# New total orders for both phases of a scan-and-attention megakernel, a new PSUM bank table, and more buffers in the scan phase

## Chip, core and metric

The kernel runs on one core of a Trainium2 chip. The metric is the time of one execution in device microseconds (us). The engines are named as the profile names them: PE is TensorE, DVE is VectorE, ACT is ScalarE, POOL is GpSimd, and SP is the engine that queues the DMAs.

## What is computed

The input is 16 sequences of 512 tokens with 256 features. A conditioning vector gives scales, shifts and gates. Cut to what matters:

```
h = layernorm(x) * (1 + ca) + sa
x = x + ga * mixer(h)          # phase 1, the scan phase
h = layernorm(x) * (1 + cb) + sb
x = x + gb * stack(h)          # phase 2, two layers

mixer(h):  xs, z = split(h @ W_in.T);  B, C = xs @ W_B.T, xs @ W_C.T
           dt = softplus(xs @ W_dt.T + b_dt)
           state[d, n] = exp(dt * A) * state[d, n] + dt * xs * B[n]   # over 512 tokens, d < 512, n < 16
           y = sum_n state * C[n] + xs * D;   return (y * silu(z)) @ W_out.T * sigmoid(gate)

layer(x):  q, k, v = split(shift(x) @ wqkv);  q, k = rotary(l2norm(q)), rotary(l2norm(k))
           x = x + local_attention(q, k, v, window 128) @ wo
           a, g = split(layernorm(shift(x)) @ w1 + b1)
           return x + (a * gelu(g)) @ w2 + b2
```

## The kernel before, in words

The two phases run one after the other. Each is a software pipeline over its sequences: 16 in the scan phase, and 32 in the second (two layers of 16). One turn of a pipeline is called a pass here. In each pass, every engine does its share of up to three neighbouring sequences.

**What sets the order.** Each phase has one string that lists all steps of a pass (`MIXER_ORDER`, `ORDER`). Each engine runs through the string and does the steps that it has a part in, so the string sets the order of every engine apart; how steps of different engines stand to each other in it decides nothing, for only semaphores tie the engines together. A step is `name:number`, and a `+` or `-` shifts it by one sequence. An engine does its steps strictly in that order: a step that waits holds up all behind it.

**Scan phase.** The 512 channels times 16 states of a sequence are cut into 32 units of 128 channels and 2 states, so a unit is a tile of 128x1024. For a unit: `bcast` (PE, L565) spreads two rows of B into one of two PSUM slots; `mul` (DVE, L737) multiplies them with dt*x; `decay` (ACT, L684) makes exp(dt*A); `scan` (DVE, L755) runs the recurrence; `cmul` (POOL, L813) multiplies with wide rows of C that a DMA has brought; `sum` (PE, L573) adds the result to `y_sum`. For ten of the 32 units, POOL makes the product (L806) and ACT writes the decay into the PSUM slot. `bcast` of a unit waits for the scan of the unit two before it, which held the same slot. `gate` (DVE, L761) closes a half of the channels and waits for that half's last sums. At L779 (`xn2`) the layer norm of the result is finished, once a sequence.

**Second phase.** For a window w of 128 tokens: `pq`, `pk`, `v` (PE, L1296) project; `psq` (ACT, L1459) squares q and k, `pss` (DVE, L1669, L1673) sums the squares, `prate` (ACT, L1466 and L1468) makes the rates, `pnorm` (DVE, L1680) scales; `score` (PE), `mask` (DVE, L1728), `exp` (ACT, L1506, eight heads), `rate` (DVE, L1745), `pn` (POOL, L1628), `pt` (PE, L1357: turned probabilities) and `att` follow. The feed-forward part of the sequence before runs among them. `hns` (DVE, L1652) cuts the normalised input in two parts for the fast matmul. Then, for a hidden chunk m from 0 to 5: `ga:m` (PE, L1407) fills bank g*m* and, for m under 5, bank a*m*; `gelu:m` (ACT, L1557) empties g*m*; `gated:m` (DVE, L1802) empties a*m*; `hh:m` (ACT, L1571) and `hl:m` (POOL, L1635) cut the product, and `wd:m` (PE, L1428) projects it down. At L1774 (`sqs`), once a sequence, the squares of the layer norm are added.

`BANK_OF` names one of eight PSUM banks for every use. PE waits before it fills a bank until the use of that bank that stands ahead of it in the order has been emptied:

```python
for back, held in ((0, self.uses[:n]), (-1, self.uses), (-2, self.uses)):
    found = [use for use in held if use[1] == bank and self.happens(use, s - lead + back + use[2])]
    if found:
        name, _, before, _, _, released, k = found[-1]
        eng.wait_ge(released.sem, released.at(...))
```

gelu and exp need different function tables on ACT. After the last gelu ahead of a step that needs the other table, the kernel loads that table (L1560); a load ahead of a gelu shows as L1557.

Of the kernel before, what the change touches and what calls it, by code (L numbers as in the profile page):

```python
# [139 lines left out]
sum-:5 bcast-:10 sum-:6 mul-:12 mul-:13 xload:0 bcast-:11 scan-:12 cload-:13 cload-:14 cload-:15 scan-:13 cload:0  # L140
cload:1 bload:6 sum-:7 cmul-:10 cload:2 mul-:14 sum-:8 cload:3 decay-:18 bcmid-:0 xs-:0 cmul-:11 cmul-:12 cmul-:13
cmul-:14 xscopy-:3 cload:4 decay-:19 cload:5 bcast-:12 sum-:9 decay-:20 xs-:1 xs-:2 decay-:21 mul-:15 scan-:14
scan-:15 mul-:16 cload:6 scan-:16 bload:9 mul-:17 bcast-:13 bcrest-:0 decay-:22 cmul-:15 mul-:18 soft-:0 scan-:17
decay-:23 bcast-:14 bcast-:15 mul-:19 cload:7 cload:8 gate-:0 bclow-:0 gate-:1 cmul-:16 cmul-:17 decay-:24 zcopy-:0
cmul-:18 cmul-:19 cmul-:20 decay-:25 sum-:10 zcopy-:1 cstore:0 sum-:11 bc-:0 bcast-:16 scan-:18 zcopy-:2 decay-:26
decay-:27 cload:9 sum-:12 zcopy-:3 decay-:28 bload:12 scan-:19 bcast-:17 cload:10 decay-:29 cmul-:21 sum-:13 mul-:20
mul-:21 soft-:1 scan-:20 xs-:3 sum-:14 bcast-:18 scan-:21 decay-:30 mul-:22 mul-:23 sum-:15 mul-:24 mul-:25 dt-:0
cmul-:22 decay-:31 scan-:22 bcast-:19 bcast-:20 decay:0 skip-:1 scan-:23 decay:1 stat:0 cload:11 bcast-:21
scan-:24 sum-:16 sum-:17 cmul-:23 bcast-:22 sum-:18 bcast-:23 decay:2 sum-:19 scan-:25 decay:3 cmul-:24 sum-:20
# [5 lines left out]
mul:3 mul:4 res:0 sum-:30 mod:0 cmul:0 scan:4 sum-:31 skip:0 decay:10 out:0 bcast:3 res:1 cmul:1 bcast:4 mul:5 out:1
dtadd-:1 sum:0 bcast:5 up:0 cmul:2 scan:5 xT:0 bcast:6 mod:1 cen2:0 decay:11 up:1 cmul:3 cmul:4 mean2:0 decay:12 mul:6
sum:1 cmul:5 mul:7 scan:6 bcast:7 mul:8 scan:7 xn2:0 decay:13 bload+:4 scan:8 xscopy:0 sum:2 decay:14 decay:15
decay:16 xscopy:1 h2:0 scan:9 mul:9 xscopy:2 bcast:8 cmul:6 var2:0 bccopy:0 mul:10 xT:1 hcut:0 mul:11 cmul:7 cmul:8
sum:3 cmul:9 sum:4 hcut:1 scan:10 scan:11 bcast:9 hT:0 decay:17 bcup:0 hT:1
# [675 lines left out]
pq:2 ga:0 pn:2.0 pss:2 ga:1 ptc:1 pn:2.1 hh:0 gated:1 gelu:1 prate:2 hl:0 pnorm:2 ga:2 ga:3 exp:3 gelu:2 pt:2.0 prot:2
gated:2 pk:3 gated:3 hh:1 gated:4 ga:4 padd:2 hh:2 rate:3 pt:2.1 wd:0 x1load:0 gelu:3 gelu:4 hh:3 gelu:5 gated:5 ga:5
ptc:2 ptr:2 pss:3 outstore:0 psq:3 pq:3 wd:1 pt:2.2 hl:1 wd:2 hh:4 prate:3 pnorm:3 hl:2 hl:3 pn:3.0 hh:5 hl:4 pt:2.3
wd:3 pt:3.0 wd:4 hl:5 vc:3 pn:3.1 pt:3.1 fin:0 fin:1 wd:5 pt:3.2 prot:3 sum:0 sum:1 turnc:0 padd:3 pt:3.3 turnc:1
onorm:2 ptc:3 v:3 store:0 att:2 turn:0 turn:1 onorm:3
# [1198 lines left out]
```

## Time and profile before

| | us |
|---|---|
| median of 3 runs | 4316.37 (4315.1 to 4318.74) |
| the profiled execution, its own time | 4316.54 |
| its span, first to last instruction | 4314.5 |
| one pass of the scan phase, most passes | 106.3 |
| one pass of the second phase, first layer | 74.35 |
| one pass of the second phase, second layer | 75.4 |
| PE, DVE, POOL busy share of the span | 94%, 85%, 61% |

The profiled execution is a separate run; its time is within 0.2 us of the median. The scan phase ends near 1790 us and the second phase is in its rhythm from about 1950 us. The span is nearly all made of passes, so it is read pass by pass: which engine has no idle time in one, and what it waits for where it has some.

### The profile page before, as it was taken

How to read it: one execution, taken by the hardware profiler on the slowest of the kernel's cores; microseconds unless marked ns; L12 is line 12 of the kernel's file. 1: busy time of each engine (PE TensorE's matmuls, PEld its weight loads, DVE VectorE, ACT ScalarE, POOL GpSimd, SP SyncE). 2: the span in 40 equal slices, each digit the busy share in tenths (PEclk: the TensorE clock that was granted, in tenths of full speed). 3: DMA queues.
4: the chain of work that ended last, by engine and by line, in shares of the span. 5: the costliest groups of instructions: out<-in, count | busy, mean ns of one | idle time of the engine just before them, and what ended most of it. 6: DMA issues, size and time to landing. Idle time of an engine off the chain costs nothing.

```text
span 4314.5 us, 60081 instructions
## 1 busy us (share of the span) xinstructions
...
## 2 busy tenths in 40 slices
...
GB/s 96 108 118 121 123 120 118 118 118 119 122 118 118 121 121 112 144 78 35 16 27 19 26 21 25 21 17 63 29 68 21 35 26 27 33 25 35 20 30 25
DMA packets 118499, 295.02 MB, mean 68 GB/s; under 512 B 21208, under 2 KB 43664, under 8 KB 118192
## 3 DMA queue, kind: packets, MB, share of 16 engines
...
q8 instruction: 160, 2.62, 0.3%
...
## 4 chain that ended last, share of the span: by engine, by line
PE 34%; DVE 14%; issue 4%; ACT 4%; DMA 1%; SPq 0%; POOL 0%; DVEq 0%; ACTq 0%
PE b_bank L1407 12%; PE b_bank L1428 6%; PE b_bank L1296 5%; PE b_bank L1357 3%; PE b_bank L1373 3%; PE b_bank L1286 3%; ACT b_scores L1506 2%; DVE b_scores L1728 2%; DVE b_qk L1680 2%; DVE b_qk_rate L1669 2%; PE b_bank L1326 1%; PE b_bank L1346 1%; DVE b_qk_rot L1695 1%; DVE b_qk_rot L1701 1%; DVE b_xc L1785 1%
## 5 line engine op out<-in xcount | busy, mean ns | idle before, releaser
L813 POOL TENSOR_TENSOR a_state<-a_state,a_c_wide 128x1024 f32<-128x1024 f32 x512 | 1196.0, 2369 | 37.4 <-DVE a_state L755 37.4
L1628 POOL TENSOR_TENSOR b_scores<-b_scores,b_row_rate 128x1024 f32<-128x1024 f32 (+1 forms) x256 | 426.5, 1682 | 969.6 <-DVE b_row_rate L1745 969.6
L573 PE MATMUL a_y_sum<-a_state,a_ident 128*128 128x512 f32 x2048 | 942.3, 598 | 0.7 <-POOL a_state L813 0.6
L755 DVE TENSOR_TENSOR_SCAN a_state<-a_decay,a_slot 128x1024 f32<-128x1024 f32 x352 | 788.9, 2271 | 1.9 <-ACT a_decay L684 0.6
L1296 PE MATMUL b_bank<-b_w_qkv,b_hx_part 128*128 128x512 f32 x2304 | 661.7, 426 | 35.2 <-DVE b_w_qkv L1830 16.2
L1506 ACT ACTIVATE b_scores<-b_scores,b_row_bias 128x256 f32<-128x256 f32 (+1 forms) x1024 | 478.0, 469 | 269.9 <-DVE b_row_bias L1734 269.9
L573 PEld LDWEIGHTS a_y_sum<-a_state,a_ident 128*128 128x128 f32 x2048 | 387.1, 191 | 401.0 <-issue 342.4
L684 ACT ACTIVATE a_decay<-a_dt,a_neg_a 128x512 f32<-128x512 f32 x704 | 458.8, 711 | 164.0 <-DVE a_state L755 163.8
L1407 PE MATMUL b_bank<-b_hn_part,b_w 128*128 128x512 f32 x2112 | 515.4, 399 | 25.6 <-DVE b_hn_part L1652 25.6
L1296 PEld LDWEIGHTS b_bank<-b_w_qkv,b_hx_part 128*128 128x128 f32 x2304 | 424.0, 193 | 157.7 <-issue 48.2
L1601 POOL TENSOR_TENSOR b_by_cos<-b_qk,b_rotary 128x1024 f32<-128x1024 f32 x128 | 336.7, 2631 | 252.0 <-DVE b_qk L1680 249.9
L1407 PEld LDWEIGHTS b_bank<-b_hn_part,b_w 128*128 128x128 f32 x2112 | 397.4, 189 | 134.4 <-DVE b_hn_part L1652 40.8
L737 DVE TENSOR_TENSOR a_slot<-a_u,a_slot 128x1024 f32<-128x1024 f32 x352 | 417.2, 1213 | 24.6 <-PE a_slot L565 24.5
L806 POOL TENSOR_TENSOR a_state<-a_u,a_b_wide 128x1024 f32<-128x1024 f32 x160 | 375.9, 2369 | 27.6 <-PE a_y_sum L573 26.4
L684 ACT ACTIVATE a_slot<-a_dt,a_neg_a 128x512 f32<-128x512 f32 x320 | 208.0, 682 | 273.1 <-DVE a_state L755 272.4
L1635 POOL TENSOR_TENSOR b_h_part<-b_h,b_h_part 128x512 fp32r<-128x512 f32 x160 | 205.2, 1291 | 267.9 <-ACT b_h_part L1571 267.9
L755 DVE TENSOR_TENSOR_SCAN a_state<-a_slot,a_state 128x1024 f32<-128x1024 f32 x160 | 357.9, 2269 | 6.7 <-ACT a_slot L684 6.4
L1728 DVE CUSTOM_DVE_ANT_0 b_scores<-b_bank,b_squares 128x256 f32<-128x256 f32 (+1 forms) x1024 | 337.5, 385 | 3.4 <-issue 3.4
L1428 PE MATMUL b_bank<-b_h_part,b_w 128*128 128x512 f32 x1088 | 296.2, 406 | 0.0
L1802 DVE SCALAR_TENSOR_TENSOR b_h<-b_bank,b_b_1a,b_gelu 128x512 f32<-128x512 f32 x192 | 143.4, 747 | 167.5 <-POOL b_h_part L1635 64.3
L565 PE MATMUL a_slot<-a_bc_parts,a_picks 96*128 96x512 bf16 x704 | 213.4, 386 | 69.0 <-DVE a_state L755 67.6
L1357 PE MATMUL b_bank<-b_squares,b_scores 128*128 128x128 f32 x1792 | 265.2, 277 | 12.3 <-DVE b_qk L1680 7.9
...
## 6 DMA issues: line engine op xcount, KB each, us to landing
a_c_wide<-bc_rows SPq DMA_DIRECT2D x256, 512.0 KB, 3.7
a_b_wide<-bc_rows SPq DMA_DIRECT2D x80, 512.0 KB, 4.8
...
b_x_res<-stack_rows SPq DMA_DIRECT2D x32, 512.0 KB, 3.3
a_xt<-in_L_attn_x SPq DMA_DIRECT2D x16, 512.0 KB, 6.2
x_rows<-a_x_t SPq DMA_DIRECT2D x16, 512.0 KB, 5.3
stack_rows<-a_h_t SPq DMA_DIRECT2D x16, 512.0 KB, 5.3
stack_rows<-b_xc SPq DMA_DIRECT2D x16, 512.0 KB, 2.6
```

Of the source, the lines that this page charges most:

```text
L573: last = nc.tensor.matmul(y_sum[dd][:], ident[:], state[state_ring.slot[q]][:, i, :], start=False, stop=(j == GROUPS - 1 and i == GROUP - 1))
L684: last = nc.scalar.activation(to[:, i, :], dt[slot][:, d, :], ACT.Exp, scale=neg_a[:, d, n:n + 1])
L737: nc.vector.tensor_tensor(slots[q % 2][:], u[slot][:, d, :].unsqueeze(1).to_broadcast([P, GROUP, SEQ]), slots[q % 2][:], ALU.mult).then_in ...
L755: nc.vector.tensor_tensor_scan(flat(h), flat(factor), flat(term), 0.0, ALU.mult, ALU.add).then_inc(scan_done.sem, 1)
L813: nc.gpsimd.tensor_tensor(h[:], h[:], c_wide[c_ring.slot[q // 2]][:], ALU.mult).then_inc(cmul_done.sem, 1)
L1296: last = nc.tensor.matmul(psum.tile(name)[:], x[:, c, w * P:(w + 1) * P].bitcast(F32R), weights[:, c, cols:cols + INNER].bitcast(F32R), st ...
L1357: last = nc.tensor.transpose(psum.tile(name)[:, n * P:(n + 1) * P], scores[w % 2][:, h, blk * WINDOW:(blk + 1) * WINDOW], ident)
L1407: last = nc.tensor.matmul(psum.tile(f"{stem}{m}")[:], weights[:, c, at * P:(at + 1) * P].bitcast(F32R), x[:, c, :].bitcast(F32R), start=(n ...
L1428: last = nc.tensor.matmul(psum.tile(f"wd{m}")[:], weights[:, k, m * P:(m + 1) * P].bitcast(F32R), x[:, held, :].bitcast(F32R), start=(k == ...
L1506: e = nc.scalar.activation(scores[w % 2][:, h, lo:hi], scores[w % 2][:, h, lo:hi], ACT.Exp, bias=row_bias[:, w, h:h + 1], accum_out=row_su ...
L1628: nc.gpsimd.tensor_tensor(probs, probs, row_rate[:, w, at].unsqueeze(2).to_broadcast([P, 4, hi - lo]), ALU.mult)\
L1728: last = nc.vector.tensor_tensor_reduce(out=scores[w % 2][:, head, lo:hi], in0=psum.tile(f"s{w}_{g}_{h}")[:, at + lo:at + hi], in1=mask[:, ...
```

## The change

It replaces the two order strings and the bank table by others with the same steps, and gives the scan phase a fourth decay buffer and a third buffer each for the wide rows of C and of B. No instruction is added or removed, table loads included. The diff, with a line or two of each table:

```diff
-DECAY_SLOTS, STATE_SLOTS, C_SLOTS, B_SLOTS = 3, 6, 2, 2
+DECAY_SLOTS, STATE_SLOTS, C_SLOTS, B_SLOTS = 4, 6, 3, 3
...
 MIXER_ORDER = """
-bcast-:30 scan-:30 bcast-:31 sq2:0 sum-:26 sum-:27 scan-:31 bload+:1 mul:0 sum-:28 decay:7 mul:1 bcast:0 bcast:1
+skip:0 scan:0 mul:1 xcopy:1 out:0 bcast:2 gate-:2 gate-:3 xscopy:0 scan:1 decay:12 bcast:3 cload:10 scan:2 h2store:0
...
 ORDER = """
-att:1 padd:1 mask:3.0 score:3.0 vc:2 hn:0 exp:2 hns:0 gelu:0 score:3.1 onorm:1 psq:2 mask:3.1 ptr:1 gated:0 rate:2
+xn:0 onorm:0 prot:1 onorm:1 padd:1 vc:2 hn:0 gelu:0 x1load:0 pk:2 mask:3.0 pn:2.0 exp:2 att:0 hns:0 att:1 psq:2 ptc:1
...
 BANK_OF = """
-pt2_3:1 g0:4 a0:0 g1:3 a1:2 g2:4 a2:6 g3:0 a3:2 g4:1 a4:3 wd0:4 wd1:5 g5:1 q_t2:2 k_t2:3 q3:0 pt3_0:7 pt3_1:7 pt3_2:0
+pt2_3:2 g0:0 a0:5 g1:0 a1:2 g2:3 a2:5 g3:7 a3:1 g4:0 a4:5 wd0:0 wd1:3 g5:7 q_t2:1 k_t2:4 q3:7 pt3_0:6 pt3_1:0 pt3_2:5
```

In the second phase PE's order around the feed-forward part was ga:0 ga:1 ga:2 ga:3 pt:2.0 pk:3 ga:4, and is ga:0 ga:1 ga:2 ga:3 pt:2.0 ga:4 now, with pk:3 ahead of ga:0. The turned key and query of window 1 (banks k_t1 and q_t1) sit in banks 5 and 3 now, and q of window 2 (q2) in bank 7.

**ACT in the second phase, around the first gelu of a sequence.** Before, from the affine step (L1542) on, a steady pass reads:

```order
L1542 ACTIVATE b_xc<-b_xc,b_ln_b,b_ln_g 128x512 x2
L1506 ACTIVATE b_scores0,b_row_sum<-b_scores0,b_row_bias 128x256 x8
L1557 ACT_TABLE_LOAD
L1557 ACTIVATE b_gelu0<-b_bank4,b_b_1g 128x512
L1459 ACTIVATE b_qk_rot<-b_bank5 128x512
L1459 ACTIVATE b_qk_rot<-b_bank7 128x512
L1474 ACTIVATE b_q_t<-b_bank2 128x4x128
L1571 ACTIVATE b_h2_part0<-b_h2 128x512
L1557 ACTIVATE b_gelu1<-b_bank3,b_b_1g 128x512
L1560 ACT_TABLE_LOAD
L1466 ACTIVATE b_qk_rate<-b_qk_rate 128x16
L1468 ACTIVATE b_qk_rate<-b_qk_rate,b_norm_bias 128x16
```

The same place after the change:

```order
L1542 ACTIVATE b_xc<-b_xc,b_ln_b,b_ln_g 128x512 x2
L1557 ACT_TABLE_LOAD
L1557 ACTIVATE b_gelu0<-b_bank0,b_b_1g 128x512
L1560 ACT_TABLE_LOAD
L1506 ACTIVATE b_scores0,b_row_sum<-b_scores0,b_row_bias 128x256 x8
L1459 ACTIVATE b_qk_rot<-b_bank7 128x512
L1459 ACTIVATE b_qk_rot<-b_bank1 128x512
L1474 ACTIVATE b_q_t<-b_bank3 128x4x128
L1466 ACTIVATE b_qk_rate<-b_qk_rate 128x16
L1468 ACTIVATE b_qk_rate<-b_qk_rate,b_norm_bias 128x16
L1571 ACTIVATE b_h2_part0<-b_h2 128x512
L1506 ACTIVATE b_scores1,b_row_sum<-b_scores1,b_row_bias 128x256 x8
```

The eight exponentials of window 2 (first L1506 row) stood ahead of the first gelu and stand behind it now, with a table load between; the square and rate steps of window 2 and the first `hh` (L1571) come behind them; and the eight exponentials of window 3 (last row) come ahead of the second gelu, which stood third after the first.

**DVE at that place.** Before, behind the last mask of window 3:

```order
L1734 TENSOR_SCALAR b_row_bias<-b_row_max 128x8
L1802 SCALAR_TENSOR_TENSOR b_h2<-b_bank0,b_b_1a,b_gelu0 128x512
L1745 RECIPROCAL b_row_rate<-b_row_sum 128x8
L1669 TENSOR_REDUCE b_qk_rate<-b_qk_rot 128x16
L1673 TENSOR_SCALAR b_qk_rate<-b_qk_rate 128x16
L1708 COPY b_k_t<-b_bank1 128x4x128
L1802 SCALAR_TENSOR_TENSOR b_h2<-b_bank2,b_b_1a,b_gelu1 128x512
L1680 TENSOR_TENSOR b_qk<-b_bank5,b_qk_rate 128x512
```

After the change:

```order
L1734 TENSOR_SCALAR b_row_bias<-b_row_max 128x8
L1745 RECIPROCAL b_row_rate<-b_row_sum 128x8
L1669 TENSOR_REDUCE b_qk_rate<-b_qk_rot 128x16
L1673 TENSOR_SCALAR b_qk_rate<-b_qk_rate 128x16
L1802 SCALAR_TENSOR_TENSOR b_h2<-b_bank5,b_b_1a,b_gelu0 128x512
L1680 TENSOR_TENSOR b_qk<-b_bank7,b_qk_rate 128x512
L1680 TENSOR_TENSOR b_qk<-b_bank1,b_qk_rate 128x512
L1695 TENSOR_TENSOR b_qk_rot<-b_qk,b_rotary 128x16x32 x2
L1802 SCALAR_TENSOR_TENSOR b_h2<-b_bank2,b_b_1a,b_gelu1 128x512
```

The first `gated` (the first L1802 row) stood first and stands behind `rate` and `pss` of window 2 now (L1745, L1669, L1673).

**DVE in the scan phase, where a sequence ends and the next begins.** Before, from the last scan of a sequence:

```order
L755 SCALAR_TENSOR_TENSOR a_state4<-a_decay1,a_slot1 128x1024
L737 TENSOR_TENSOR a_slot0<-a_u1,a_slot0 128x1024
L737 TENSOR_TENSOR a_slot1<-a_u1,a_slot1 128x1024
L761 TENSOR_TENSOR a_u0<-a_y_sum0,a_sz0 128x512
L755 SCALAR_TENSOR_TENSOR a_state0<-a_decay0,a_slot0 128x1024
L761 TENSOR_TENSOR a_u0<-a_y_sum1,a_sz0 128x512
L755 SCALAR_TENSOR_TENSOR a_state1<-a_decay1,a_slot1 128x1024
L755 SCALAR_TENSOR_TENSOR a_state2<-a_slot0,a_state2 128x1024
```

After the change:

```order
L755 SCALAR_TENSOR_TENSOR a_state4<-a_decay2,a_slot1 128x1024
L737 TENSOR_TENSOR a_slot0<-a_u1,a_slot0 128x1024
L755 SCALAR_TENSOR_TENSOR a_state0<-a_decay0,a_slot0 128x1024
L737 TENSOR_TENSOR a_slot1<-a_u1,a_slot1 128x1024
L761 TENSOR_TENSOR a_u0<-a_y_sum0,a_sz0 128x512
L761 TENSOR_TENSOR a_u0<-a_y_sum1,a_sz0 128x512
L755 SCALAR_TENSOR_TENSOR a_state1<-a_decay1,a_slot1 128x1024
L755 SCALAR_TENSOR_TENSOR a_state2<-a_slot0,a_state2 128x1024
```

The gates of the second half (L761) stood on either side of the next sequence's first scan, and both stand behind it and the second product now. On PE there, the order was `bcast:0 bcast:1 sum:29 sum:30 sum:31` (0 and 1 of the next sequence), and is `bcast:0 sum:29 bcast:1 sum:30 sum:31` now. The scans of both sides also use the fourth decay buffer. Elsewhere in that pass, PE takes `z:0 z:1` ahead of `sum:21` and not behind it, and takes `dt:1` out from ahead of `bcast:28` and puts it behind `bcast:31`.

## Rows read from the trace of the kernel before

**Rows 1.** One step of each phase over its steady passes: count, first and last start.
```profile
L779 DVE TENSOR_TENSOR a_xc<-a_xc,a_work x15: 1192/1193/1195, 205.1 to 1696.1; 128x1024 f32<-128x1024 f32 x15
...
L1774 DVE TENSOR_TENSOR b_h<-b_h x14: 709/710/715, 1973.4 to 2939.9; 128x512 f32<-128x512 f32 x14
```

**Rows 2.** Busy time of each engine by window, with granted clock and DMA share.
```profile
core 0: us, PE busy (x) PEld busy (x) DVE busy (x) ACT busy (x) POOL busy (x), PEclk, DMA share, GB/s
499.90:606.20 106.30, 100.17 (x299) 48.79 (x298) 103.66 (x68) 73.68 (x127) 102.80 (x47) 1.00 0.37 121
712.40:819.80 107.40, 101.72 (x299) 49.45 (x298) 103.79 (x68) 74.73 (x131) 102.98 (x47) 0.98 0.37 120
1340.00:1344.40 4.40, 4.40 (x8) 1.92 (x7) 4.40 (x4) 1.29 (x3) 3.66 (x3) 0.61 0.30 113
2267.60:2341.90 74.30, 73.48 (x457) 55.74 (x457) 61.31 (x152) 45.34 (x117) 29.98 (x18) 1.00 0.06 22
```

**Rows 3.** Waits in one scan-phase pass, 499.9 to 606.15: total, times, longest.
```profile
PEld a_slot L565 <- DVE a_state L755: 9.5, 13, 2.1
...
DVE a_u L761 <- PE a_y_sum L573: 3.8, 2, 1.9
...
DVE a_slot L737 <- PE a_slot L565: 0.4, 1, 0.4
DVE a_state L755 <- ACT a_slot L684: 0.3, 1, 0.3
```

**Rows 4.** Timeline of VectorE at the end of that pass.
```profile
596.97 4.46 DVE L755 TENSOR_TENSOR_SCAN a_state<-a_decay,a_slot 128x1024 f32<-128x1024 f32 x2
601.34 2.33 DVE L737 TENSOR_TENSOR a_slot<-a_u,a_slot 128x1024 f32<-128x1024 f32 x2
605.56 0.69 DVE L761 TENSOR_TENSOR a_u<-a_y_sum,a_sz 128x512 f32<-128x512 f32 x1 [1.89 <-PE a_y_sum L573]
```

**Rows 5.** Timeline of TensorE there.
```profile
594.86 0.61 PE L565 MATMUL a_slot<-a_bc_parts,a_picks 96*128 96x512 bf16 x2 [1.57 <-DVE a_state L755]
...
601.48 0.60 PE L565 MATMUL a_slot<-a_bc_parts,a_picks 96*128 96x512 bf16 x2 [0.43 <-DVE a_state L755]
601.92 5.32 PE L573 MATMUL a_y_sum<-a_state,a_ident 128*128 128x512 f32 x12
```

**Rows 6.** The page's row on the DMAs of C: issues, KB each, us to landing.
```profile
a_c_wide<-bc_rows SPq DMA_DIRECT2D x256, 512.0 KB, 3.7
```

**Rows 7.** Timeline of ScalarE in the second phase, start us, us.
```profile
2281.64 0.49 ACT L1506 ACTIVATE b_scores<-b_scores,b_row_bias 128x256 f32<-128x256 f32 x1
...
2285.69 1.28 ACT L1557 ACT_TABLE_LOAD   x1
2286.98 0.69 ACT L1557 ACTIVATE b_gelu<-b_bank,b_b_1g 128x512 f32<-128x512 f32 x1
2287.57 1.08 ACT L1459 ACTIVATE b_qk_rot<-b_bank 128x512 f32<-128x512 f32 x2
...
2289.19 0.63 ACT L1571 ACTIVATE b_h_part<-b_h 128x512 fp32r<-128x512 f32 x1
...
2290.44 1.28 ACT L1560 ACT_TABLE_LOAD   x1
2291.74 0.22 ACT L1466 ACTIVATE b_qk_rate<-b_qk_rate 128x16 f32<-128x16 f32 x1
...
2296.25 1.28 ACT L1557 ACT_TABLE_LOAD   x1
```

**Rows 8.** Timeline of VectorE there.
```profile
2288.40 0.75 DVE L1802 SCALAR_TENSOR_TENSOR b_h<-b_bank,b_b_1a,b_gelu 128x512 f32<-128x512 f32 x1 [1.03 <-PE b_bank L1407]
...
2289.18 1.17 DVE L1669 TENSOR_REDUCE b_qk_rate<-b_qk_rot 128x16 f32<-128x1024 f32 x1
2290.38 0.88 DVE L1673 TENSOR_SCALAR b_qk_rate<-b_qk_rate 128x16 f32<-128x16 f32 x1
```

**Rows 9.** Timeline of TensorE there.
```profile
2285.23 11.47 PE L1407 MATMUL b_bank<-b_hn_part,b_w 128*128 128x512 f32 x48 [0.55 <-DVE b_hn_part L1652]
```

More of the change, by code:

```diff
@@ L139 @@
 MIXER_ORDER = """
[L140 to L149, printed above, removed]
@@ L155 @@
[L155 to L159, printed above, removed]
+scan-:10 scan-:11 cmul-:6 cmul-:7 scan-:12 scan-:13 bcast-:13 bcmid-:0 xT-:1 xs-:0 xscopy-:3 xs-:1 decay-:19 soft-:0
```

48 lines of the change are left out of this document (31 added, 17 removed).

## The prediction

> **What bounds the kernel now.** I read the span pass by pass. The views of one step a sequence give the rhythm: 14 gaps from 205.1 to 1696.1 make 106.5 us a pass in the scan phase, and 13 gaps from 1973.4 to 2939.9 make 74.35 us in the first layer of the second phase [rows 1]. The busy times by window then say who has no room. In a scan-phase pass of 106.3 us, VectorE is busy for 103.66 and GpSimd for 102.80; in a pass of 74.3 us of the second phase, TensorE is busy for 73.48, and nobody else for more than 61.31 [rows 2]. So an order can give back 2.6 us a pass in the first phase (VectorE's idle time), and in the second about 0.9 us of TensorE's idle time plus what hides in stretched rows. It can cost any amount, wherever one of these two is made to wait.
>
> **Scan phase, the gates.** VectorE's idle time stands in three places: 1.89 us before the gate at 605.56, about 0.4 before one product that waits for its `bcast`, and 0.3 before a scan that waits for ScalarE [rows 3, 4]. The gate waits for `sum:30`. TensorE first waited 0.43 us for `bcast:1`, and then ran `sum:29` to `sum:31` in one block of 5.32 us from 601.92, so `sum:30` was done near 605.4 [rows 5]. After the change VectorE does a product (1.15), a scan (2.2) and a product (1.15) behind the last scan, which ended at 601.4 [rows 4]: the gate comes at 605.9. TensorE does `sum:29` ahead of `bcast:1`, while it used to wait for that slot, and has `sum:30` done before 605 and `sum:31` near 606.5, when the second gate comes. Both gates find their sums, and 1.9 us are gained. `z:0` comes a sum earlier (1.7 us), so ScalarE's copy no longer delays the decay that VectorE waited 0.3 for; `dt:1` no longer stands ahead of `bcast:28` and `bcast:29`, which ends the 0.4. `dt:1` (2.8 us by its place in the trace, in the time of two sums) falls behind `bcast:31`, where TensorE had 1.57 and 0.43 us of waits to spare [rows 5]; what it delays is `sum:28`, which nobody wants for some microseconds.
>
> I followed the rest of the pass in the same way, by durations and places. The hidden edits: `hcut` and `xn2` move by a few instructions on VectorE, and `sq2`, `dev2` and `mod` on ScalarE, which has 30 us idle in such a pass [rows 2] as cover. The stores and loads that SP is moved past cost nothing as long as a load of C lands (3.7 us) within the four products of GpSimd, 9.4 us, that lie between the freeing of a buffer and its next use; the third buffer only widens that [rows 6]. If the cover were gone, GpSimd would wait a landing a pass, 3.7 us. The gain is bounded by 0 and 2.6; I take 2.35, since only a small wait (0.1 to 0.3) is left at places that I could follow. 15 gaps between 16 sequences: **-35 us**, bounds 0 and -39.
>
> **Second phase, the first gelu.** Set 0 at the start of `ga:0` on TensorE (2285.23) [rows 9]. Eight halves of `ga` take 11.3 us, so g0 is full at 1.4 and seen at 1.6. In the trace ScalarE had done the exponentials of window 2 before (2281.64 to 2285.69) and was through the gelu 2.4 us after 0 [rows 7]; the first `gated` ended at 3.9 [rows 8]. After the change, each link by its row [rows 7, 8]:
> - gelu 0.69, to 2.3; the table load that is now here 1.28, to 3.6
> - eight exponentials 4.05, to 7.6; the two squares 1.08, to 8.7
> - VectorE, whose `pss` now stands ahead of `gated`: the sum 1.17 and the floor 0.2 (0.88 in the row, stretched under a GpSimd instruction), to 10.0; `gated` 0.75, to 10.7
>
> `gated:0` is what empties bank a0, and the new table gives its bank, 5, to a2. TensorE wants a2 after five halves, at 7.05. It waits until 10.7: **3.65 us**. (g2 waits inside this time already, for the copy of the turned query, which also stands behind the exponentials now.)
>
> The second wait: the first `hh` needs that `gated` and takes 0.63, to 11.4; the exponentials of window 3 are ahead of gelu:1 now, 4.05, to 15.4; the table load 1.28, to 16.7; the gelu 0.69, to 17.4 [rows 7]. Bank 0 of g1 is given to g4. TensorE has done a2, g3, a3 (4.2) and a block of turns (0.35) at 15.3: it waits **2.1 us**, and 0.1 more for `gated:2`, which empties bank 5 for a4. Queued behind on TensorE is the whole rest of the pass. Its own work is the same, so the pass grows by 5.85.
>
> Against it: the 0.55 us wait for the cut of the input ahead of `ga:0` [rows 9] and the rest of the 0.9 idle can go, and two fewer switches between turned blocks and projections, and stretched rows, may give as much again. I take 1.25 back (bounds 0 and 2.5). Net 4.6 us, in the 31 passes that hold both a feed-forward part and the window-2 exponentials of the next sequence: **+143 us**, bounds 104 and 181.
>
> By the Trainium skill (ScalarE: Activation LUTs, What ACT_TABLE_LOAD costs) a table switch costs 1283 ns and a drain of 1380 ns. Here the load at 2290.44 is followed by the next instruction at 2291.74 [rows 7], so no drain shows, and the sum takes 1.28. By the page, two drains would be new in the chain, 2.8 us a pass, and the estimate would be 86 us higher; rival 4 is of that kind.
>
> **The sum.** The profiled execution's own time is 4316.5, and the median of the runs 4316.4, so nothing has to be corrected: 4316.5 - 35 + 143 = **4424 us**. About 0.2% is what a measurement can tell from no change. Start and end of the phases, with no rhythm, I take at 0, within 10 us.
>
> **Rivals.**
> 1. *The main case*, chance 0.78: as above, 4424, alone 4375 to 4475.
> 2. *The clock falls as well*, 0.10. TensorE's granted clock goes to half (1.2 GHz) for short stretches after waits of 1.6 us in some scan-phase passes: in 1340.00 to 1344.40 it is 0.61, that is 3.4 us at half clock, and a pass with such a stretch takes 107.4 instead of 106.3 [rows 2]. If waits of 3.65 us did it in every second-phase pass, and the next wait of 2.1 did not cover it, 1.7 us of work would be lost each time, 53 us in all: 4477. I expect most to be covered, for it comes just before a wait for ScalarE.
>  The Trainium skill (TensorE: Matmul & The Clock Gate, HAM oscillation) says that a kernel whose matmul bursts are parted by long waits pays for warming up at each; by it this rival would be the main case.
> 3. *The order wins*, 0.10. The chain through ScalarE is off TensorE's path. This decides at one point: `gated:0` must end within 7.05 us of the start of `ga:0`, or the waits for hn_cut must have hidden as much before. Then the second phase only gains its 0.9 a pass, 28 us, and the scan phase its 35: 4253. Against it: every link above has a row, and ScalarE and VectorE work in order.
> 4. *A switch of table costs more than its load*, 0.01. If ScalarE stood still after each load for as long again (1.28), two new ones in the chain would make 2.6 us a pass, 79 in all: 4503. No row shows such a stop;
> 5. *Neither phase moves*, 0.01: 4316.
>
> A scan phase that gains nothing lifts case 1 to 4459, and stays in its range. The range 4365 to 4480 leaves out rivals 3 to 5 and the tails of the first two. Faster 0.10, within 0.2% 0.01, slower 0.89.
>
> **What would show it.** The scan phase: 104.1 us a pass, no wait of VectorE for `sum` over 0.3. The second phase: 79 us a pass; TensorE with two waits in L1407, some 3.6 and 2.1 us, for ScalarE or VectorE (L1474, L1802, L1557); TensorE busy near 93% there. The prediction is wrong if L1407 waits nowhere, if the waits differ by over 1.5 us, or if the scan phase doesn't move.

## The result and the profile after

| | us |
|---|---|
| before, median of 4 runs | 4316.7 (4315.1 to 4318.7) |
| after, median of 4 runs | 4415.2 (4413.2 to 4415.6) |
| ratio | 1.0227, 95% interval 1.0209 to 1.0245 |
| profiled execution after, span | 4413.5 |

The kernel is 98.5 us slower. Predicted were 4424, that is 107.5 us slower. The two phases moved in opposite directions. The view of one step by its starts, which answers to [rows 1]:

```profile
L779 DVE TENSOR_TENSOR a_xc<-a_xc,a_work x15: 1206/1206/1208, 206.1 to 1656.8; 128x1024 f32<-128x1024 f32 x15
...
L1774 DVE TENSOR_TENSOR b_h<-b_h x14: 683/684/686, 1931.0 to 2957.4; 128x512 f32<-128x512 f32 x14
```

Fourteen gaps make 103.6 us a pass in the scan phase (106.5 before), and thirteen make 78.95 us in the second phase's first layer (74.35 before). The last `xn2` of all starts at 1749.5, and started at 1792.6: 43.1 us won. The second phase loses 141.9 us from its first `sqs` to its last (2439.8 against 2297.9), the stretch between the two phases is 0.7 us longer, and the end behind the last `sqs` 0.5 shorter. Together they make 99.0 us, the difference of the spans.

The busy times by window, a scan pass and a second-phase pass, answer to [rows 2]:

```profile
core 0: us, PE busy (x) PEld busy (x) DVE busy (x) ACT busy (x) POOL busy (x), PEclk, DMA share, GB/s
481.00:584.70 103.70, 100.13 (x299) 48.93 (x298) 103.36 (x67) 73.62 (x126) 102.76 (x47) 1.00 0.37 123
2418.40:2497.30 78.90, 75.04 (x457) 57.08 (x456) 58.71 (x152) 46.24 (x116) 30.31 (x17) 0.98 0.06 21
2427.40:2430.80 3.40, 3.23 (x8) 2.55 (x9) 3.33 (x6) 2.26 (x9) 1.79 (x2) 0.50 0.00 0
```

VectorE now has 0.3 us to spare in a scan pass, where it had 2.6. TensorE, in the second phase, has 3.9 us of idle time where it had 0.8, and its busy time has grown by 1.6 us though its work is the same: the last row shows 3.4 us, right behind the wait of 3.39 us shown below, in which the granted clock is 0.50, its lower level of 1.2 GHz.

In the scan pass nothing of VectorE's three old waits [rows 3] is left but one of 0.2 (a row of waits reads: who waited for whom, us in total, times, longest):

```profile
DVE a_slot L737 <- PE a_slot L565: 0.2, 1, 0.2
```

In the second phase, the timeline of TensorE around the first linear layer answers to [rows 9]:

```profile
2418.43 5.75 PE L1407 MATMUL b_bank<-b_hn_part,b_w 128*128 128x512 f32 x24
2427.57 7.33 PE L1407 MATMUL b_bank<-b_hn_part,b_w 128*128 128x512 f32 x24 [3.39 <-ACT b_q_t L1474]
2434.74 0.60 PE L1357 MATMUL b_bank<-b_squares,b_scores 128*128 128x128 f32 x4
2435.81 3.10 PE L1407 MATMUL b_bank<-b_hn_part,b_w 128*128 128x512 f32 x12 [0.47 <-ACT b_gelu L1557]
```

The 48 products that ran in one block of 11.47 us (six for each half of a `ga`) are parted after g0, a0, g1 and a1 by 3.39 us. The other 24 take 7.33 us, not 5.75, and then comes a second wait of 0.47. ScalarE in that stretch answers to [rows 7]:

```profile
2420.03 0.69 ACT L1557 ACTIVATE b_gelu<-b_bank,b_b_1g 128x512 f32<-128x512 f32 x1 [6.11 <-PE b_bank L1407]
2420.74 1.28 ACT L1560 ACT_TABLE_LOAD   x1
2422.03 0.51 ACT L1506 ACTIVATE b_scores<-b_scores,b_row_bias 128x256 f32<-128x256 f32 x1
...
2425.98 1.06 ACT L1459 ACTIVATE b_qk_rot<-b_bank 128x512 f32<-128x512 f32 x2
2426.94 0.58 ACT L1474 ACTIVATE b_q_t<-b_bank 128x512 f32<-128x512 f32 x1
2428.53 0.21 ACT L1466 ACTIVATE b_qk_rate<-b_qk_rate 128x16 f32<-128x16 f32 x1 [1.01 <-DVE b_qk_rate L1673]
...
2429.19 0.63 ACT L1571 ACTIVATE b_h_part<-b_h 128x512 fp32r<-128x512 f32 x1
2429.72 0.49 ACT L1506 ACTIVATE b_scores<-b_scores,b_row_bias 128x256 f32<-128x256 f32 x1
```

ScalarE sits idle for 6.11 us, waiting for g0, with the exponentials of window 2 behind the gelu. The copy of the turned query (L1474), which frees bank 3 for g2, ends at 2427.52, and TensorE goes on 0.05 us later. VectorE answers to [rows 8]:

```profile
2427.07 1.22 DVE L1669 TENSOR_REDUCE b_qk_rate<-b_qk_rot 128x16 f32<-128x1024 f32 x1 [0.76 <-ACT b_qk_rot L1459]
2428.32 0.17 DVE L1673 TENSOR_SCALAR b_qk_rate<-b_qk_rate 128x16 f32<-128x16 f32 x1
2428.41 0.75 DVE L1802 SCALAR_TENSOR_TENSOR b_h<-b_bank,b_b_1a,b_gelu 128x512 f32<-128x512 f32 x1
```

The first `gated` ends at 2429.16, that is 10.7 us after the start of `ga:0`, where the prediction's chain had put it.

### The profile page after: what moved, and what is told of

The parts are those of the page before. It is cut to its first block, busy times and chain, and to the rows that moved or that the text cites. A ratio compares the mean times of both kernels' runs of the same rounds, so it can differ in the third digit from the quotient of the medians.

```text
span 4413.5 us, 60079 instructions
## 1 busy us (share of the span) xinstructions
PE 4091.0 (93%) x19614; PEld 2666.1 (60%) x19614; DVE 3594.1 (81%) x5981; ACT 2695.5 (61%) x5767; POOL 2646.5 (60%) x1297
## 4 chain that ended last, share of the span: by engine, by line
PE 47%; ACT 9%; DVE 3%; issue 1%; DMA 0%; POOL 0%; SPq 0%; DVEq 0%
PE b_bank L1296 12%; PE b_bank L1428 6%; PE b_bank L1407 6%; PE b_bank L1286 5%; PE b_bank L1346 5%; PE b_bank L1373 5%; ACT b_scores L1506 4%; PE b_bank L1357 4%; PE b_bank L1326 3%; ACT L1560 1%; ACT b_gelu L1557 1%; DVE b_qk_rate L1669 1%; PE b_bank L1392 1%; ACT b_qk_rot L1459 1%; ACT L1557 1%
## 5 line engine op out<-in xcount | busy, mean ns | idle before, releaser
L1628 POOL TENSOR_TENSOR b_scores<-b_scores,b_row_rate 128x1024 f32<-128x1024 f32 (+1 forms) x256 | 442.8, 1741 | 1094.4 <-DVE b_row_rate L1745 1094.4
L1407 PE MATMUL b_bank<-b_hn_part,b_w 128*128 128x512 f32 x2112 | 569.9, 426 | 129.0 <-ACT b_q_t L1474 101.5
L1296 PE MATMUL b_bank<-b_w_qkv,b_hx_part 128*128 128x512 f32 x2304 | 650.1, 420 | 19.8 <-DVE b_w_qkv L1830 15.9
L1506 ACT ACTIVATE b_scores<-b_scores,b_row_bias 128x256 f32<-128x256 f32 (+1 forms) x1024 | 478.1, 468 | 170.7 <-DVE b_row_bias L1734 170.3
L1407 PEld LDWEIGHTS b_bank<-b_hn_part,b_w 128*128 128x128 f32 x2112 | 424.8, 205 | 257.6 <-ACT b_q_t L1474 114.5
L1601 POOL TENSOR_TENSOR b_by_cos<-b_qk,b_rotary 128x1024 f32<-128x1024 f32 x128 | 320.9, 2507 | 341.8 <-DVE b_qk L1680 339.7
L1669 DVE TENSOR_REDUCE b_qk_rate<-b_qk_rot 128x16 f32<-128x1024 f32 x128 | 155.9, 1218 | 177.4 <-ACT b_qk_rot L1459 177.3
L1428 PE MATMUL b_bank<-b_h_part,b_w 128*128 128x512 f32 x1088 | 286.5, 402 | 0.0
L1802 DVE SCALAR_TENSOR_TENSOR b_h<-b_bank,b_b_1a,b_gelu 128x512 f32<-128x512 f32 x192 | 140.5, 745 | 158.2 <-POOL b_h_part L1635 81.4
```

The source lines that it names most:

```text
L1296: last = nc.tensor.matmul(psum.tile(name)[:], x[:, c, w * P:(w + 1) * P].bitcast(F32R), weights[:, c, cols:cols + INNER].bitcast(F32R), st ...
L1407: last = nc.tensor.matmul(psum.tile(f"{stem}{m}")[:], weights[:, c, at * P:(at + 1) * P].bitcast(F32R), x[:, c, :].bitcast(F32R), start=(n ...
L1428: last = nc.tensor.matmul(psum.tile(f"wd{m}")[:], weights[:, k, m * P:(m + 1) * P].bitcast(F32R), x[:, held, :].bitcast(F32R), start=(k == ...
L1506: e = nc.scalar.activation(scores[w % 2][:, h, lo:hi], scores[w % 2][:, h, lo:hi], ACT.Exp, bias=row_bias[:, w, h:h + 1], accum_out=row_su ...
L1628: nc.gpsimd.tensor_tensor(probs, probs, row_rate[:, w, at].unsqueeze(2).to_broadcast([P, 4, hi - lo]), ALU.mult)\
```

## The experiments

Twelve kernels ran. The kernel before was timed with each group of four: 4316.2, 4313.0 and 4315.1 us. So a difference between kernels of two groups is good to about 3 us.

### The two phases apart

`scan_new` has the new scan-phase string and buffer counts only; `second_new` has the new `ORDER` and `BANK_OF` only.

```diff
 # scan_new, from before
-DECAY_SLOTS, STATE_SLOTS, C_SLOTS, B_SLOTS = 3, 6, 2, 2
+DECAY_SLOTS, STATE_SLOTS, C_SLOTS, B_SLOTS = 4, 6, 3, 3
 MIXER_ORDER = """
...
 # second_new, from before
 ORDER = """
...
 BANK_OF = """
...
```

> The new scan-phase order and its buffer counts alone; the second phase has its old order and old bank table. If the two phases' shares simply add: the profile after shows the last layer norm of the scan phase 43 us earlier, so this runs 43 us below before, near 4273 us (4266 to 4280), with 103.7 us a scan-phase pass and 74.35 us a pass of the second phase's first layer. Rival, the two halves are tied (the second phase starts from another state of banks and buffers and gives part back): over 4285. What the prediction said of this phase, -35 us, gives 4281.

> The new second-phase order and bank table alone; the scan phase is as before. If the shares add: 141 us above before, near 4458 us (4450 to 4466), with 78.9 us a pass in the first layer and two waits in L1407 for ScalarE. Rival, the second phase's loss needs the new scan phase: under 4440.

Measured: `scan_new` 4271.5 us, ratio 0.9896 (0.9881 to 0.9910), and `second_new` 4454.0, ratio 1.0317 (1.0301 to 1.0332). That is 44.7 us less and 137.8 more. The sum of the two, 93.1, is within 6 us of the 98.5 of the whole. The phases add, and each can be studied alone.

### The second phase: two waits or one debt

```diff
 # copy_gated, from after
-xn:0 onorm:0 prot:1 onorm:1 padd:1 vc:2 hn:0 gelu:0 x1load:0 pk:2 mask:3.0 pn:2.0 exp:2 att:0 hns:0 att:1 psq:2 ptc:1
+xn:0 onorm:0 prot:1 onorm:1 padd:1 vc:2 hn:0 gelu:0 x1load:0 pk:2 mask:3.0 pn:2.0 att:0 hns:0 att:1 ptc:1 exp:2 psq:2
-score:3.0 score:3.1 prate:2 mask:3.1 pk:3 ptr:1 pq:2 rate:2 pss:2 hl:0 gated:0 pnorm:2 hh:0 ga:0 exp:3 pn:2.1 ga:1
+score:3.0 score:3.1 prate:2 mask:3.1 pk:3 ptr:1 pq:2 gated:0 rate:2 pss:2 hl:0 pnorm:2 hh:0 ga:0 exp:3 pn:2.1 ga:1
```

> From after. ScalarE makes the copy of the turned query ahead of the exponentials of window 2, which stand ahead of the squares as before; VectorE does the first gated product ahead of rate and pss of window 2. So both g2 and a2 find their banks empty, and the first wait of L1407 is gone. Theory A, the two waits are two prices that add: a pass loses the first wait, 3.4 us, 31 times, 4310 us. Theory B, the two waits are one debt: gelu:1 comes 17.3 us after the start of ga:0 whatever TensorE did before, behind both sets of exponentials and two table loads, and TensorE wants its bank for g4 at 11.65 when nothing stopped it before; the first wait goes and the second grows to 5.7 us: 4415 us if the half-clock stretch stays covered, and up to 1.7 us a pass more, 4468, if it now lies behind the single wait where nothing covers it.

Measured: 4423.4 us, ratio 1.0244 (1.0226 to 1.0261), no faster than after. Theory B holds, and theory A (4310) is out. TensorE's rows in two passes of this kernel:

```profile
2186.24 8.55 PE L1407 MATMUL b_bank<-b_hn_part,b_w 128*128 128x512 f32 x36
2198.16 3.06 PE L1407 MATMUL b_bank<-b_hn_part,b_w 128*128 128x512 f32 x12 [3.37 <-DVE b_qk L1680]
2203.89 3.11 PE L1407 MATMUL b_bank<-b_hn_part,b_w 128*128 128x512 f32 x12 [2.23 <-ACT b_gelu L1557]
...
2265.38 8.55 PE L1407 MATMUL b_bank<-b_hn_part,b_w 128*128 128x512 f32 x36
2277.30 4.61 PE L1407 MATMUL b_bank<-b_hn_part,b_w 128*128 128x512 f32 x12 [3.36 <-DVE b_qk L1680]
2283.03 3.11 PE L1407 MATMUL b_bank<-b_hn_part,b_w 128*128 128x512 f32 x12 [0.68 <-ACT b_gelu L1557]
```

Both banks that were disputed (g2's, a2's) are free in time: 36 products run in one piece. TensorE then stops at g3, whose bank 7 holds q of window 2, until `pnorm:2` (L1680) empties it; and that step stands at the end of the same chain (exponentials, squares, sums, rates). Which resource shows the wait has changed, its total hardly has: 3.37 + 2.23 = 5.6 us in the first pass. What has not changed is when `gelu:1` lets g4 start: 17.65 us after the start of `ga:0` here (2203.89 and 2283.03), and 17.38 in the pass of the kernel after shown above (2435.81). That 0.27 us later, 31 times, is the 8 us by which this kernel is slower than after. I had written that the second wait would grow to 5.7; it is 2.23, and the third user of a late bank takes the rest.

The second pass of the fence shows what the clock costs. There the 12 products of g3 and a3 take 4.61 us and not 3.06, and the next wait is 0.68 and not 2.23: 1.55 more in the one, 1.55 less in the other, and both passes are 79.1 to 79.2 us. A half-clock stretch costs nothing while TensorE is going to wait for `gelu:1` anyway.

```diff
 # exp2_first, from after
-xn:0 onorm:0 prot:1 onorm:1 padd:1 vc:2 hn:0 gelu:0 x1load:0 pk:2 mask:3.0 pn:2.0 exp:2 att:0 hns:0 att:1 psq:2 ptc:1
+xn:0 onorm:0 prot:1 onorm:1 padd:1 vc:2 hn:0 x1load:0 pk:2 mask:3.0 pn:2.0 exp:2 gelu:0 att:0 hns:0 att:1 psq:2 ptc:1
```

> From after, with one step of ScalarE moved: the first gelu behind the exponentials of window 2 and not ahead of them. The number of table loads stays. g2 finds its bank at 5.4 us after the start of ga:0 (wanted at 5.75), a2 near 6.9 (wanted at 7.05): the first wait is gone; gelu:1 comes at 13.6, g4 wants its bank at 11.65: one wait of 1.9 to 2.2 us is left. Both theories A and B of the run above: 3.4 to 3.7 us less a pass than after, 4300 to 4310 us. If the loss has nothing to do with ScalarE's chain (banks, the place of pk:3, the queue of TensorE): no change, 4415.

Measured: 4289.6 us, ratio 0.9938 (0.9923 to 0.9952). One step moved on one engine takes 125.6 us off the kernel after, 4.05 us a pass, more than the 3.4 to 3.7 expected. The start of g4 says how: it comes 13.47 us after the start of `ga:0` in the last rows of this section, 3.9 earlier than in after. The groups of instructions by line, for after and for this kernel (instructions, busy us, mean ns of one, idle us before them in total and by what ended it):

```profile
L1407 PE MATMUL b_bank<-b_hn_part,b_w 128*128 128x512 f32 x2112 | 569.9, 426 | 129.0 <-ACT b_q_t L1474 101.5 <-ACT b_gelu L1557 18.4 <-DVE b_hn_part L1652 8.8
```
```profile
L1407 PE MATMUL b_bank<-b_hn_part,b_w 128*128 128x512 f32 x2112 | 514.7, 399 | 59.1 <-ACT b_gelu L1557 50.3 <-DVE b_hn_part L1652 8.8
```

The idle time ahead of L1407 fell by 69.9 us, and its busy time by 55.2: 125.1 together, which is the measured gain. With the long wait the half-clock stretches went as well. The one wait left, 1.67 us, brings none in its train in steady passes:

```profile
2240.14 11.36 PE L1407 MATMUL b_bank<-b_hn_part,b_w 128*128 128x512 f32 x48
...
2253.61 3.11 PE L1407 MATMUL b_bank<-b_hn_part,b_w 128*128 128x512 f32 x12 [1.67 <-ACT b_gelu L1557]
```

### The rest of the debt

```diff
 # gelu1_next, from exp2_first: gelu:1 directly behind ptc:1
-xn:0 onorm:0 prot:1 onorm:1 padd:1 vc:2 hn:0 x1load:0 pk:2 mask:3.0 pn:2.0 exp:2 gelu:0 att:0 hns:0 att:1 psq:2 ptc:1
+xn:0 onorm:0 prot:1 onorm:1 padd:1 vc:2 hn:0 x1load:0 pk:2 mask:3.0 pn:2.0 exp:2 gelu:0 att:0 hns:0 att:1 psq:2 ptc:1 gelu:1
...
 # gelu1_bank, from gelu1_next
-pt2_3:2 g0:0 a0:5 g1:0 a1:2 g2:3 a2:5 g3:7 a3:1 g4:0 a4:5 wd0:0 wd1:3 g5:7 q_t2:1 k_t2:4 q3:7 pt3_0:6 pt3_1:0 pt3_2:5
+pt2_3:2 g0:0 a0:5 g1:0 a1:2 g2:3 a2:5 g3:7 a3:1 g4:0 a4:2 wd0:0 wd1:3 g5:7 q_t2:1 k_t2:4 q3:7 pt3_0:6 pt3_1:0 pt3_2:5
```

> From exp2_first (4289.6 us, 75.0 us a pass, one wait of 1.67 us for gelu:1 ahead of g4). ScalarE's gelu:1 stands behind the copy of the turned query now, ahead of the rates and the exponentials of window 3; the number of table loads stays. g4 finds bank 0 empty. But a4 takes bank 5, which gated:2 empties, and gelu:2 comes at 13.6 us after the start of ga:0, gated:2 ends near 14.5, and TensorE wants a4 at 13.05: a wait of about 1.4 us for VectorE at a4 takes the place of the old one. 4280 to 4287 us. Rival, the wait was the last: 1.7 us a pass less, 4238.

> As gelu1_next, and a4 takes bank 2, which gated:1 empties near 12 us after the start of ga:0. No product of the first linear layer waits: 1.6 us less a pass than exp2_first, 73.4 us, 31 times: 4238 us (4230 to 4250), which is below both kernels and below scan_new. If gated:1, behind the scaling and the rotary steps of window 2 on VectorE, comes later than 13.05, a wait of under 1 us is left, 4240 to 4265. If pt2_3, which takes bank 2 next, now waits for gated:4, the wait shows in L1357.

Measured: 4273.2 us, ratio 0.9907 (0.9893 to 0.9920), and 4257.4 us, ratio 0.9869 (0.9855 to 0.9882). In `gelu1_next` the wait moved to a4, as expected, and is 1.12 us where 1.4 was expected, which is why the time is below the 4280 to 4287 written down:

```profile
2252.56 1.66 PE L1407 MATMUL b_bank<-b_hn_part,b_w 128*128 128x512 f32 x6 [1.12 <-DVE b_h L1802]
```

With a4 in bank 2 no product of L1407 waits in a steady pass, but 0.47 us show up at the turned probabilities, which wait for ScalarE's copy of the ones before (not for `gated:4`, as feared):

```profile
2248.02 3.04 PE L1407 MATMUL b_bank<-b_hn_part,b_w 128*128 128x512 f32 x12
2251.53 0.66 PE L1357 MATMUL b_bank<-b_squares,b_scores 128*128 128x128 f32 x4 [0.47 <-ACT b_probs_t L1518]
```

The pass is 73.9 us, against 78.95 in after and 74.35 before; 73.4 and 4238 us (4230 to 4250) were expected, and the 0.47 us is what is missing. `gelu1_bank` is the fastest kernel here: 1.3% below before and 158 us below after. Most of the 1.3% is the scan phase's: `scan_new`, with the old second phase, is 1.0% below before.

### The scan phase: order or buffers

```diff
 # slots_fewer, from scan_new
-DECAY_SLOTS, STATE_SLOTS, C_SLOTS, B_SLOTS = 4, 6, 3, 3
+DECAY_SLOTS, STATE_SLOTS, C_SLOTS, B_SLOTS = 3, 6, 2, 3
 # slots_d3, from scan_new
-DECAY_SLOTS, STATE_SLOTS, C_SLOTS, B_SLOTS = 4, 6, 3, 3
+DECAY_SLOTS, STATE_SLOTS, C_SLOTS, B_SLOTS = 3, 6, 3, 3
 # scan_old_new_slots, from before
-DECAY_SLOTS, STATE_SLOTS, C_SLOTS, B_SLOTS = 3, 6, 2, 2
+DECAY_SLOTS, STATE_SLOTS, C_SLOTS, B_SLOTS = 4, 6, 3, 3
```

> From scan_new: three decay buffers and two for the wide rows of C, as before the change, under the new order; the third B buffer stays. If the gain of the scan phase is the order's: no change, 4271.5 us (within 4), since no row shows VectorE or GpSimd waiting long for a load of C, and ScalarE waits for a free decay buffer behind VectorE only while VectorE is busy. Rival, the buffers carry part of it: ScalarE's decays come later at one or two places and VectorE waits 0.3 to 1 us a pass for one, 4276 to 4287.

> From scan_new, three decay buffers instead of four; C and B keep three each. In slots_fewer, VectorE waits 2.33 us a pass for a decay that ScalarE writes at 498.03, behind silu, softplus and four table loads in one stretch from 488.29. If the fourth decay buffer is what covers that stretch: the same wait and 106.1 us a pass, near 4307 us. If it was the third C buffer: no change from scan_new, 4271 us.

> The kernel before with the new buffer counts alone, both orders and the bank table old. In the trace of before VectorE waits 0.3 us a pass for ScalarE's decay and 2.3 for TensorE. If buffers alone give nothing: within 5 us of before. If the fourth decay buffer is worth something to the old order too: at most 0.3 us a pass.

Measured: `slots_fewer` 4308.7 us, ratio 0.9990 (0.9981 to 0.9999); `slots_d3` 4307.9, 0.9984 (0.9975 to 0.9993); `scan_old_new_slots` 4315.7, 0.9999 (0.9990 to 1.0008). My expectation for the first was wrong: without the extra decay buffer the new order keeps 4 to 7 of its 45 us, each against the kernel before of its own group. `slots_d3` says that it is the decay buffer: with or without the third C buffer the two ratios lie within each other's intervals. The last one says that the buffers alone are worth nothing under the old order. Most of the gain is in neither alone; it needs both.

VectorE and ScalarE in `slots_d3`, by their timelines (L638 is silu, L667 softplus, and each of the two has a table load ahead of it and one behind):

```profile
493.33 2.28 DVE L755 TENSOR_TENSOR_SCAN a_state<-a_decay,a_slot 128x1024 f32<-128x1024 f32 x1
497.95 4.47 DVE L755 TENSOR_TENSOR_SCAN a_state<-a_slot,a_state 128x1024 f32<-128x1024 f32 x2 [2.34 <-ACT a_slot L684]
```
```profile
485.52 1.33 ACT L684 ACTIVATE a_decay<-a_dt,a_neg_a 128x512 f32<-128x512 f32 x2 [3.10 <-DVE a_state L755]
486.87 1.28 ACT L638 ACT_TABLE_LOAD   x1
488.17 1.91 ACT L638 ACTIVATE a_sz<-a_sz 128x2048 f32<-128x2048 f32 x1
490.10 1.28 ACT L639 ACT_TABLE_LOAD   x1
491.39 1.33 ACT L684 ACTIVATE a_decay<-a_dt,a_neg_a 128x512 f32<-128x512 f32 x2
492.74 1.28 ACT L663 ACT_TABLE_LOAD   x1
494.04 1.27 ACT L667 ACTIVATE a_dt<-a_work,a_b_dt 128x512 f32<-128x512 f32 x2
495.32 1.28 ACT L669 ACT_TABLE_LOAD   x1
496.62 2.52 ACT L684 ACTIVATE a_slot<-a_dt,a_neg_a 128x512 f32<-128x512 f32 x4
```

From 486.87 to 496.62 ScalarE does silu, softplus and four table loads, and one decay. Just ahead of it, ScalarE waited 3.10 us for VectorE to free a decay buffer: it had the time, and no place to put the next decay. VectorE uses up what is buffered and then waits 2.34 us. A fourth buffer lets ScalarE enter that stretch one decay further ahead, 2.3 us of VectorE's scan time, and in `scan_new` the wait is gone.

Why does the old order do with three? It has no such stretch. ScalarE in the kernel before:

```profile
481.97 1.26 ACT L667 ACTIVATE a_dt<-a_work,a_b_dt 128x512 f32<-128x512 f32 x2
...
508.85 1.91 ACT L638 ACTIVATE a_sz<-a_sz 128x2048 f32<-128x2048 f32 x1
```

Softplus and silu start 26.9 us apart there, and 5.9 us in `slots_d3` (488.17 and 494.04). The new order put them together, and the fourth decay buffer pays for that. The prices do not add, either: the buffer's 37 us and the 28 of the gates (below) make 65, and the phase won 45. That two waits near each other on VectorE cover one another here too is likely, and not shown: no run has the gates' edits undone and three decay buffers.

```diff
 # silu_apart, from slots_fewer: silu-:0 from behind gate-:1 to behind decay:6
-scan-:17 gate-:0 bclow-:0 scan-:18 cload:4 decay-:31 sum-:16 decay:0 sum-:17 bcast-:22 gate-:1 silu-:0 sum-:18
+scan-:17 gate-:0 bclow-:0 scan-:18 cload:4 decay-:31 sum-:16 decay:0 sum-:17 bcast-:22 gate-:1 sum-:18
...
-decay:5 decay:6 scan-:22 norm:0 cmul-:22 scan-:23 xcopy:0 cmul-:23 sq2:0 cmul-:24 cmul-:25 sum-:21 z-:2 cmul-:26
+decay:5 decay:6 silu-:0 scan-:22 norm:0 cmul-:22 scan-:23 xcopy:0 cmul-:23 sq2:0 cmul-:24 cmul-:25 sum-:21 z-:2 cmul-:26
```

> From slots_fewer (three decay buffers, two for C, new order; 106.1 us a pass), with one step of ScalarE moved: silu behind decay:6, six decays behind softplus, and not just ahead of it. If the loss there is the stretch in which silu (1.9 us), softplus (1.3) and four loads (5.1) stand together with one decay between them: the wait of 2.33 us goes with no buffer added, 103.7 to 104.5 us a pass, 4272 to 4284 us. If three buffers are too few for the new order anywhere: the wait stays or shows elsewhere, 4300 us or more.

Measured: 4319.1 us, ratio 1.0008 (0.9999 to 1.0017). This missed in time and hit in mechanism. The wait of the scans for a decay is gone without a buffer added; but silu now holds up ScalarE's share of the next input, and VectorE waits 3.1 us once a pass at L717:

```profile
DVE a_h_part L717 <- ACT a_h_part L624: 3.1, 1, 3.1
```

The new wait can't be what hides the old one: it falls some 85 us ahead of the scans that waited in `slots_d3`, and whatever lead it gave ScalarE is used up by then, for right ahead of softplus ScalarE waits 0.84 us for a free decay buffer (at 494.53 in `silu_apart`). So the crowded stretch does cause the wait in `slots_d3`; whether some place for silu gives the whole gain with three decay buffers stays open. The new order with two B buffers wasn't tried, so what the third one is worth stays open too.

### The gates

```diff
 # gates_back, from scan_new
-skip:0 scan:0 mul:1 xcopy:1 out:0 bcast:2 gate-:2 gate-:3 xscopy:0 scan:1 decay:12 bcast:3 cload:10 scan:2 h2store:0
+skip:0 mul:1 gate-:2 scan:0 gate-:3 xcopy:1 out:0 bcast:2 xscopy:0 scan:1 decay:12 bcast:3 cload:10 scan:2 h2store:0
 # gates_sums_back, from gates_back
-sum-:27 scan-:28 bcast-:31 cload:7 scan-:29 dt-:1 mul-:30 sum-:28 cload:8 bcast:0 dtadd-:0 sum-:29 bcast:1 mul-:31
+sum-:27 scan-:28 bcast-:31 cload:7 scan-:29 dt-:1 mul-:30 sum-:28 cload:8 bcast:0 dtadd-:0 bcast:1 sum-:29 mul-:31
```

> From scan_new (new scan phase, old second phase; 4271.5 us, 103.65 us a scan pass). VectorE alone is changed: the two gates of the second half stand on either side of the next sequence's first scan again, as before the change. In the trace of scan_new the last scan of a sequence ends at 583.98 and sum:30 at 586.7; two products more bring VectorE to 586.2. If the place of the gates on VectorE was what freed the 1.9 us wait: some 1.9 us a pass come back, 4300 us. If most of it came from TensorE, which has sum:30 done 2.7 us after the last scan and not 4.0 as before: only 0.5 us a pass, 4279 us. If some other wait takes it up: 4271.5.

> From scan_new, both edits around the gates undone: VectorE has the two gates on either side of the first scan, as in gates_back, and TensorE takes bcast:1 ahead of sum:29. If the 1.9 us wait was shared between TensorE's late sum:30 and the early gate: the wait at the first gate grows from gates_back's 0.5 us to 1.4 or more, 1.4 to 1.9 us a pass over scan_new, 4292 to 4300 us. If TensorE's place of sum:29 doesn't matter: as gates_back, 4279 us.

Measured: 4279.6 us, ratio 0.9922 (0.9908 to 0.9935), and 4299.8, ratio 0.9962 (0.9949 to 0.9974). The first gate's row, in `gates_back` and in `gates_sums_back`:

```profile
492.44 0.69 DVE L761 TENSOR_TENSOR a_u<-a_y_sum,a_sz 128x512 f32<-128x512 f32 x1 [0.49 <-PE a_y_sum L573]
```
```profile
491.08 0.69 DVE L761 TENSOR_TENSOR a_u<-a_y_sum,a_sz 128x512 f32<-128x512 f32 x1 [1.89 <-PE a_y_sum L573]
```

Both edits undone, the 1.89 us of [rows 4] is back to the hundredth, 28 us of the kernel. With TensorE's half kept, 0.49 us is left, 8 us. So when the gates stand early, TensorE's one swapped pair removes 1.4 us and VectorE's move the last 0.5. What VectorE's move is worth with TensorE's pair back was not run.

## Why the prediction was right, and where it was not

**The sum.** 4424 predicted, 4415.2 measured. Second phase: +143 predicted, 142 in the trace. Scan phase: -35 predicted with bounds of 0 and -39, -43 in the trace, so outside its bounds.

**The chain at the first gelu.** Right in every link: `gated:0` ended at 10.7 us after `ga:0`, as worked out, and the pass became 78.95 us, 79 predicted. What first stopped TensorE in the trace was the copy of the turned query (bank 3), which the prediction had put inside the same wait: 3.39 us, at g2. In a pass at full clock, that of 2655.53 below, it stops once more, at a2, for `gated:0`. The weight load shows it:

```profile
PEld b_bank L1407 <- DVE b_h L1802: 0.4, 1, 0.4
```

That is why its 24 products take 6.10 us and not 5.75, and 3.39 and 0.35 make 3.7 where the prediction had 3.65. In a pass with a half-clock stretch a2 comes later by itself, and that stop is gone.

**The second wait.** 2.1 us predicted, 0.47 in the pass shown and about 0.4 in most. By the prediction's own sign ("if the waits differ by over 1.5 us") that is a miss, by 1.6 in the pass shown. The missing part is the half-clock stretch. In a pass without one, the wait is 1.72; in one with twice the length, none is left. In every pass of the first two kinds g4 starts 17.4 us after `ga:0`, the prediction's own figure for `gelu:1`; in the third the slow work ends later than that, and it starts at 17.8 to 18.0. The rows of these two passes, and then the starts of `sqs` at the ends of each, the double one first:

```profile
2655.53 5.75 PE L1407 MATMUL b_bank<-b_hn_part,b_w 128*128 128x512 f32 x24
2664.67 6.10 PE L1407 MATMUL b_bank<-b_hn_part,b_w 128*128 128x512 f32 x24 [3.39 <-ACT b_q_t L1474]
2672.92 3.11 PE L1407 MATMUL b_bank<-b_hn_part,b_w 128*128 128x512 f32 x12 [1.72 <-ACT b_gelu L1557]
...
2585.39 8.51 PE L1407 MATMUL b_bank<-b_hn_part,b_w 128*128 128x512 f32 x24 [3.39 <-ACT b_q_t L1474]
2594.09 3.06 PE L1407 MATMUL b_bank<-b_hn_part,b_w 128*128 128x512 f32 x12
```
```profile
L1774 DVE TENSOR_TENSOR b_h<-b_h x2: 684/684/684, 2562.5 to 2641.8; 128x512 f32<-128x512 f32 x2
...
L1774 DVE TENSOR_TENSOR b_h<-b_h x2: 684/684/684, 2641.8 to 2720.7; 128x512 f32<-128x512 f32 x2
```

The pass with no half-clock row is 78.9 us long, and so is the one of 2418.43 with 3.4 us, and the one with the double stretch is 79.3. The prediction's "most to be covered" holds: the clock fell in 23 of the 28 steady passes of the trace, and it cost some 0.4 to 0.6 us in the five where the slow work outlasted the debt.

**What the prediction had not seen** is that its two waits are not two prices. It added 3.65 and 2.1, and the sum was right because it is the time at which `gelu:1` comes, less the time at which TensorE wants g4. Whoever had repaired the first wait by the prediction's account (bank a0 or the query's copy) would have expected 105 us and got nothing, as `copy_gated` shows.

**The 1.25 given back** was of the right size. TensorE's L1407 lost its wait for the cut ahead of `ga:0` in steady passes (0.55 us), and a pass of the new order without its wait is 73.3 us (75.0 less 1.67 in `exp2_first`), 1.05 below the old pass of 74.35. That is why the new order, repaired, beats the old one in this phase, by 0.45 us a pass in `gelu1_bank`. Where the other half of the 1.05 comes from is not shown.

**The scan phase** was mis-sized by 8 us, and one step was left out of it. The gates' 1.9 us is right, to the hundredth, and takes both moves that the prediction names. The pass came to 103.6 and not 104.1, since VectorE is left with hardly any idle time, and the 107.4 us passes, which held a half-clock stretch, are gone with TensorE's waits there. But among the "hidden edits" the prediction names three moved steps of ScalarE, with its 30 idle microseconds as cover, and not silu, which the new order puts just ahead of softplus; and it does not name the fourth decay buffer at all. The cover is not there where it counts: between 486.87 and 496.62 in `slots_d3` ScalarE has none. Taken out alone, the buffer costs some 37 us (2.4 us a pass), nearly the whole gain. The cost left out and the buffer left out cancel, for both were part of the change: that the -35 came near is luck in this part. The third C buffer was indeed worth nothing that the runs can tell.

**The rivals.** The order does not win in the second phase: alone it is 137.8 us slower (`second_new`), and no kernel with the first gelu ahead of the exponentials came under 4415. The clock does fall, as rival 2 had it, without the 53 us. A table switch costs its load and no more in these rows: the gelu ends at 2420.72, the load starts at 2420.74 and the first exponential at 2422.03. The Trainium skill (ScalarE: Activation LUTs, What ACT_TABLE_LOAD costs) adds a drain of 1380 ns to each switch, which these rows do not show. By the Trainium skill (TensorE: Matmul & The Clock Gate, HAM oscillation), long waits between bursts make TensorE pay for warming up at each. The rows agree on the clock in 23 of 28 passes, and disagree on the time, because here the slow stretch falls before another wait.
